# Attention and FFN on one core: another order of chunks, pairs, fills and loads, a third place for query tokens, and no copy of the input in DRAM

## The edit

The chunks are taken in natural order, and pairs in the order 6, 0, 7, 1, 5, 2, 3, 4 in the first three groups. The fills of a chunk are spread 3, 3, 4, 1 over its tiles with 3 at its end. The first loads of w_kvb and w_qb are issued ahead of the input tiles 1 to 3. A third place holds query tokens, and the tokens of the second pair are loaded during the preparation. Each output projection of the first group is added to rows loaded from x, and the copy of x to y_dram is gone. The FFN's scale is loaded and negated late, and the rotary projection of the second pair lies in slot 4.

```diff
 def chunk(c):
-    return (c + 1) % NCH
+    return c
...
+            self.cq_more = attention_only.enter_context(nc.sbuf_tensor("cq_more", [P, 2, KR, 256], F32R))
...
-        beside = [range(0, 3), range(3, 7), range(7, 10), range(10, 12)]
-        at_end = range(12, 14)
+        beside = [range(0, 3), range(3, 6), range(6, 10), range(10, 11)]
+        at_end = range(11, 14)
...
-            sp.dma_start(m.y_dram.rearrange("t p d -> (t p) d"), x).then_inc(m.y_stored, 16)
+            sp.wait_ge(cq_free, 16 * 2)
+            load_tokens(sp, m, 1)
...
             load_x(0, 0)
             pool.wait_ge(wa_loaded, 32)
+            load_kv(0, 0)
+            load_wq_rows(0)
             for t in range(1, 4):
                 load_x(0, t)
-            load_kv(0, 0)
-            load_wq_rows(0)
             load_wo_rows(0)
...
-PAIR_ORDER = [[0, 7, 1, 6, 2, 5, 3, 4]] * 3 + [[4, 7, 3, 6, 2, 5, 1, 0]]
+PAIR_ORDER = [[6, 0, 7, 1, 5, 2, 3, 4]] * 3 + [[4, 7, 3, 6, 2, 5, 1, 0]]
...
+            if s == -1 and use[0] == "pe":
+                at = 4
...
-                late = 1 if s == -1 else 3
+                late = 3
...
     yield W_SLOT, FFN, ("w_load",)
+    yield W_SLOT + 3, FFN, ("negate",)
...
-CQ_PLACE = [CQ_COUNT[s] % 2 for s in range(N_PAIR)]
+CQ_PLACE = [(0, 2, 1)[CQ_COUNT[s] % 3] for s in range(N_PAIR)]
...
             def load_y(o):
-                sp.dma_start(y[:, o % 2, :], m.y_dram[tile_of(o)]).then_inc(y_loaded[o % 2], 16)
+                source = x_v[tile_of(o)] if o < NT else m.y_dram[tile_of(o)]
+                sp.dma_start(y[:, o % 2, :], source).then_inc(y_loaded[o % 2], 16)
...
-                new = [n for n in range(s + 1, N_PAIR) if CQ_COUNT[n] == CQ_COUNT[s] + 2]
+                new = [n for n in range(s + 1, N_PAIR) if CQ_COUNT[n] == CQ_COUNT[s] + 3]
...
-                if s == 1:
+                if s == 0:
                     store_tables()
...
-            sp.dma_start(w_scale, scale_w.rearrange("(o p) -> p o", p=P), allow_slow_non_contiguous=True
-                         ).then_inc(w_loaded, 16)
...
-            sp.wait_ge(y_stored, 16)
-            load_tokens(1)
+            load_tokens(sp, m, next(n for n in range(N_PAIR) if CQ_COUNT[n] == 2))
...
-            nc.vector.memset(half, -0.5).then_inc(consts_set, 1)
-            nc.vector.memset(minus, -1.0).then_inc(consts_set, 1)
-            nc.vector.memset(epsilon, LN_EPS).then_inc(consts_set, 1)
-            dve.wait_ge(w_loaded, 16)
-            nc.vector.tensor_scalar(w_scale, w_scale, -1.0, None, ALU.mult).then_inc(consts_set, 1)
             dve.wait_ge(mask_turned, 1)
...
+                elif what == "negate":
+                    negate_scale()
```

More of the change, by code:

```diff
@@ L77, in __init__ @@
         self.bias_rows = sb("bias_rows", [P, HID])[:, :]
+        self.ffn_small = sb("ffn_small", [P, 1536])[:, :]
         self.wo = sb("wo", [P, 2, HG, HID], F32R)
@@ L99, in __init__ @@
         self.cq_free = ctx.enter_context(nc.semaphore("cq_free"))
+        self.cq_loaded = [ctx.enter_context(nc.semaphore(f"cq_loaded{n}")) for n in range(3)]
         self.y_dram = nc.dram_tensor("y_dram", (NT, P, HID), F32, kind="Internal").ap()
@@ L885, in ffn_waits_for @@
         yield PROJECTION_STEPS[-1]
+    elif what == "negate":
+        yield ("w_load",)
     elif what == "w_scale":
-        yield ("w_load",)
+        yield ("negate",)
     elif what == "w_turn":
@@ L1000, with cq_loads, cq_place, load_tokens @@
 CQ_COUNT = [sum(new_tokens(n) for n in range(s + 1)) for s in range(N_PAIR)]
-CQ_PLACE = [CQ_COUNT[s] % 2 for s in range(N_PAIR)]
-def attention_phase(nc, m, w_ffn, scale_w, bias, out):
+CQ_PLACE = [(0, 2, 1)[CQ_COUNT[s] % 3] for s in range(N_PAIR)]
+def cq_loads(count):
+    return count // 3 + (count % 3 > 0)
+def cq_place(m, s):
+    return m.cq_more[:, :, :, :] if CQ_PLACE[s] == 2 else m.cq[:, :, :, CQ_PLACE[s] * 2 * P:CQ_PLACE[s] * 2 * P + 2 * P]
+def load_tokens(sp, m, s):
+    half = pair_of(s) % 2 * 2 * P
+    sp.dma_start(stored(cq_place(m, s).rearrange("p a k n -> p (a k) n")),
+                 m.cq_dram[pair_of(s) // 2].rearrange("p (a n) -> p a n", n=512)[:, :, half:half + 2 * P]
+                 ).then_inc(m.cq_loaded[CQ_PLACE[s]], 16)
+def attention_phase(nc, m, x, w_ffn, scale_w, bias, out):
     with ExitStack() as ctx:
@@ L1034, in attention_phase @@
         x_b = [stored(part[:, :, :].rearrange("p e n -> p (e n)")) for part in (by_cos, by_sin)]
-        ffn_small = sb("ffn_small", [P, 108])
-        w_scale = ffn_small[:, 0:4]
-        half, minus, epsilon, spare = [ffn_small[:, n:n + 1] for n in range(4, 8)]
+        ffn_small = m.ffn_small
+        w_scale = m.small[:, 0:4]
+        half, minus, epsilon, spare = [m.small[:, n:n + 1] for n in range(4, 8)]
         bn_x = [ffn_small[:, 8 + 6 * b:14 + 6 * b] for b in range(4)]
@@ L1049, in attention_phase @@
         wo_loaded = sem("wo_loaded")
-        cq_loaded = [sem(f"cq_loaded{n}") for n in range(2)]
+        cq_loaded = m.cq_loaded
         y_loaded = [sem(f"y_loaded{n}") for n in range(2)]
@@ L1088, in attention_phase @@
         w_loaded = sem("w_loaded")
+        scale_loaded = sem("scale_loaded")
         bias_loaded = sem("bias_loaded")
@@ L1142, in copied_count, with cq_tokens @@
             return FIRST[it] - it + t
-        def cq_tokens(a, k, s, at, n):
-            at += CQ_PLACE[s] * 2 * P
-            return m.cq[:, a, k, at:at + n]
+        def cq_tokens(a, k, s):
+            return cq_place(m, s)[:, a, k, :]
         def q_slot(it):
@@ L1164, in attention_phase @@
         out_v = out.rearrange("(t p) d -> t p d", p=P)
+        x_v = x.rearrange("(t p) d -> t p d", p=P)
         MADE = 4
@@ L1179, in next_y @@
                 if o + 1 < N_ITER and tile_of(o + 1) != tile_of(o):
-                    sp.wait_ge(y_stored, 16 * (o + 1))
+                    if o:
+                        sp.wait_ge(y_stored, 16 * o)
                     load_y(o + 1)
@@ L1184, in next_y @@
                 if o + 1 < N_ITER and tile_of(o + 1) == tile_of(o):
-                    sp.wait_ge(y_stored, 16 * (o + 2))
+                    sp.wait_ge(y_stored, 16 * (o + 1))
                     load_y(o + 1)
@@ L1190, in load_ffn @@
                 sp.wait_ge(projected, len(PROJECTIONS))
+                sp.dma_start(w_scale, scale_w.rearrange("(o p) -> p o", p=P), allow_slow_non_contiguous=True
+                             ).then_inc(scale_loaded, 16)
                 sp.dma_start(w_rows, w_ffn.rearrange("(o p) i -> p o i", p=P)).then_inc(w_loaded, 16)
@@ L1199, in load_x @@
                     sp.wait_ge(x_scaled, u - 3)
-                sp.wait_ge(y_stored, 16 * (given["stores"] + 1))
+                sp.wait_ge(y_stored, 16 * given["stores"])
                 sp.dma_start(x_in[u % 4], m.y_dram[OUT_ORDER[u]]).then_inc(x_loaded[u % 4], 16)
@@ L1209, in next_wo @@
                 sp.dma_start(words(m.wo), m.wo_dram[group(o)]).then_inc(wo_loaded, 16)
[L1211 to L1216, removed]
             def next_tokens(u):
@@ L1224, in next_tokens @@
                     sp.dma_start(words(m.wq), m.wq_dram[group(2 * s)]).then_inc(wq_loaded, 16)
-                new = [n for n in range(s + 1, N_PAIR) if CQ_COUNT[n] == CQ_COUNT[s] + 2]
+                new = [n for n in range(s + 1, N_PAIR) if CQ_COUNT[n] == CQ_COUNT[s] + 3]
                 if new and CQ_COUNT[s + 1] > CQ_COUNT[s]:
-                    load_tokens(new[0])
+                    load_tokens(sp, m, new[0])
             def store_tables():
@@ L1297, in _ @@
                 sp.wait_ge(out_stored[b], 16 * (NT // 4))
-            sp.wait_ge(y_stored, 16 * (N_ITER - 1))
-            for n in range(2):
-                sp.wait_ge(cq_loaded[n], 16 * ((CQ_COUNT[-1] + n) // 2))
+            sp.wait_ge(y_stored, 16 * (N_ITER - 2))
+            for n in range(3):
+                sp.wait_ge(cq_loaded[n], 16 * sum(CQ_PLACE[s] == n and new_tokens(s) for s in range(N_PAIR)))
             sp.wait_ge(wq_loaded, 16 * (G - 1))
@@ L1334, in loaded @@
                 if CQ_COUNT[s]:
-                    pe.wait_ge(cq_loaded[CQ_PLACE[s]], 16 * ((CQ_COUNT[s] + 1) // 2))
+                    pe.wait_ge(cq_loaded[CQ_PLACE[s]], 16 * cq_loads(CQ_COUNT[s]))
                 if s and s % (NT // 2) == 0:
@@ L1347, in project_q @@
                             mm = pe.matmul(aux(u)[:, e * 2 * P:e * 2 * P + 2 * P], m.wq[:, a, k, h * C:h * C + C],
-                                           cq_tokens(b, k, s, 0, 2 * P), start=(n == 0), stop=(n == 3 * KR - 1))
+                                           cq_tokens(b, k, s), start=(n == 0), stop=(n == 3 * KR - 1))
                             n += 1
@@ L1557, in scale_weights @@
                 if o == 0:
-                    act.wait_ge(w_loaded, 32)
+                    act.wait_ge(w_loaded, 16)
                     act.wait_ge(consts_set, 4)
@@ L1651, in invert @@
                 b = u % 4
+                if u == 0:
+                    pool.wait_ge(consts_set, 3)
```

(9 more changed lines are left out.)

## The computation

```python
cq = rms_norm(x @ w_qa.T, q_a_ln_w)                     # 384
q = (cq @ w_qb.T)                                       # 16 heads x (128 + 64)
ckv = x @ w_kva.T                                       # 128 + 64
ckv_l = rms_norm(ckv[..., :128], kv_a_ln_w)
kv = ckv_l @ w_kvb.T                                    # 16 heads x (128 + 128)
# the last 64 of q and ckv get rotary angles (cos, sin)
scores = einsum(q_full, k_full) * scale; causal mask; softmax
out = einsum(attn, v) @ w_o.T
x = layernorm(x + out)
x = layernorm(x + x @ (ffn_w * scale_weight[:, None]).T + ffn_bias)
```

## Where the time went without the edit

| what | value |
|---|---|
| time, median of 3 (range) | 1794.01 us (1792.3 to 1794.37) |
| the profiled execution: time, span | 1790.59 us, 1788.5 us |
| TensorE busy | 1702.5 us, 95% |
| VectorE, ScalarE, GpSimd busy | 1375.1, 1124.7, 962.8 us |
| 18 to 31.2 us: TensorE busy, granted clock | 0.48 us, 0.64 |
| 31.2 to 36 us | 4.74 us, 0.58 |
| 164 to 176 us | 8.22 us, 0.82 |
| 176 to 190.5 us | 10.63 us, 0.56 |
| 190.5 to 203 us | 8.14 us, 0.98 |
| 300 to 400 us | 99.72 us, 1.00 |

### Profiler output for the unedited kernel

One profiled execution on the slowest core, in us unless ns is written; L12 is line 12 of the kernel. 1 busy time (PEld: TensorE's weight loads), 2 busy tenths in 40 slices (PEclk: granted clock), 3 DMA queues, 4 the chain that ended last, 5 costly groups with the idle time before them and its releaser, 6 DMA issues.

```text
span 1788.5 us, 27870 instructions
## 1 busy us (share of the span) xinstructions
PE 1702.5 (95%) x8729; PEld 1395.2 (78%) x8729; DVE 1375.1 (77%) x2502; ACT 1124.7 (63%) x2133; POOL 962.8 (54%) x901
## 2 busy tenths in 40 slices
PE   4997899999999999999999899999999999999986
PEld 3665778888888788888888788888888888888553
DVE  1454678888887878888888788888888988888753
ACT  2553356667666657666757566676667766766752
POOL 2320245556555545566555556566555655655864
PEclk8999899999999999999999999999999999999999
DMA  7785512121323221221322321212213111213221
GB/s 238 263 328 217 159 57 74 60 83 48 112 71 95 74 92 60 78 66 61 131 69 71 107 65 60 83 51 101 73 55 124 47 61 42 65 42 101 70 79 58
DMA packets 111943, 169.46 MB, mean 95 GB/s; under 512 B 13504, under 2 KB 84160, under 8 KB 109440
## 3 DMA queue, kind: packets, MB, share of 16 engines
q1 hardware_dynamic: 105456, 128.22, 22.3%
q10 hardware_dynamic: 1728, 24.12, 3.2%
q0 software_dynamic: 4624, 15.47, 2.7%
HBM read 104.34 MB, written 67.63 MB: 96 GB/s over the span
## 4 chain that ended last, share of the span: by engine, by line
PE 80%; DVE 3%; issue 2%; ACT 2%; DMA 2%; POOL 1%; SPq 0%; ACTq 0%; POOLq 0%; DVEq 0%
PE rows L1382 32%; PE rows L1445 7%; PE bank L1412 6%; PE bank L1415 6%; PE bank L1413 6%; PE rows L1347 5%; PE bank L1445 3%; PE bank L1347 2%; PE rows L1360 2%; PE rows L1469 2%; PE bank L1402 1%; PE bank L1360 1%; PE bank L1469 1%; PE rows L1431 1%; PE rows L1391 1%
## 5 line engine op out<-in xcount | busy, mean ns | idle before, releaser
L1641 POOL TENSOR_TENSOR split_p<-pool,split_p 128x512 fp32r<-128x512 f32 x544 | 702.5, 1293 | 503.6 <-ACT split_p L1536 503.2
L1382 PE MATMUL rows<-q_c,key_c 128*128 128x512 f32 x1632 | 475.8, 400 | 1.7 <-DVE top L1759 1.7
L1524 ACT COPY pool<-rows 128x512 f32<-128x512 f32 x480 | 281.8, 587 | 235.6 <-PE rows L1382 234.9
L1759 DVE TENSOR_TENSOR top<-rows,top 128x512 f32<-128x512 f32 x420 | 288.8, 688 | 136.6 <-ACT pool L1524 133.5
L1774 DVE TENSOR_TENSOR pool<-bank,pool 128x512 f32<-128x512 f32 x544 | 369.5, 679 | 25.5 <-PE bank L1402 25.5
L1529 ACT ACTIVATE pool<-pool 128x512 f32<-128x512 f32 x544 | 345.8, 636 | 13.8 <-DVE pool L1774 13.2
L1536 ACT CAST split_p<-pool 128x512 fp32r<-128x512 f32 x544 | 333.3, 613 | 13.3 <-PE bank L1415 13.2
L1382 PE MATMUL rows<-q_pe,key_pe 128*128 128x512 f32 x1088 | 337.2, 391 | 4.0 <-DMA q_pe<-pe_dram 4.0
L1786 DVE TENSOR_TENSOR bank<-bank,pool 128x512 f32<-128x512 f32 x480 | 330.9, 689 | 0.4 <-ACT pool L1529 0.4
L1382 PEld LDWEIGHTS rows<-q_c,key_c 128*128 128x128 f32 x1632 | 289.0, 189 | 48.7 <-DVE top L1759 3.2
L1382 PEld LDWEIGHTS rows<-q_pe,key_pe 128*128 128x128 f32 x1088 | 204.1, 188 | 49.6 <-DMA q_pe<-pe_dram 4.5
(11 more groups left out here) (181 smaller groups left out, 2065.0 us busy)
## 6 DMA issues: line engine op xcount, KB each, us to landing
cq<-cq_dram SPq DMA_DIRECT2D x30, 768.0 KB, 4.8
y<-y_dram SPq DMA_DIRECT2D x64, 256.0 KB, 3.0
q_pe<-pe_dram SPq DMA_DIRECT2D x128, 128.0 KB, 2.6
y_dram<-y SPq DMA_DIRECT2D x62, 256.0 KB, 2.0
wq_dram<-wq ACTq DMA_DIRECT2D x4, 2304.0 KB, 11.4
wo_dram<-wo ACTq DMA_DIRECT2D x4, 2048.0 KB, 10.4
pe_dram<-by_sin SPq DMA_DIRECT2D x32, 256.0 KB, 2.1
pe_dram<-by_cos SPq DMA_DIRECT2D x32, 256.0 KB, 2.1
```

The costliest lines, as they stand in the source:

```text
L1382: mm = pe.matmul(by_head(out), k, q, start=(z == 0), stop=(z == 4))
L1524: nc.scalar.copy(slot(n), SCORES[n % N_SCORES]).then_inc(scores_copied, 1)
L1641: nc.gpsimd.tensor_tensor(split_p[:, n % 2, 1, :], slot(n), stored(split_p[:, n % 2, 0, :]), ALU.subtract).then_inc(p_lo, 1)
L1759: nc.vector.tensor_tensor(out, SCORES[n % N_SCORES], slot(number(it, 0)) if t == 1 else out, ALU.max).then_inc(scores_maxed, 1)
```

## Measured

The edit saved 1.6% of the run time.

The changed kernel takes 1762.09 us (median of 4, 1760.2 to 1763.62) against 1793.15 us of the kernel before (median of 4 beside it): a ratio of 0.9836, 95% interval 0.9823 to 0.9849, or 29.4 us. The spans of the two profiled executions are 1760.5 and 1788.5 us. TensorE's busy time has hardly changed (1704.2 against 1702.5 us); what went is idle time, 56.3 us of the span in place of 86.0. In the changed kernel the score products are L1406 (before L1382), the output projection L1469 (L1445), the projections of q L1371 (L1347) and of the rotary part L1384 (L1360).

A forecast was written before the change was run, and what follows sets the result against it. TensorE was taken as the bound, busy 1702.5 of 1788.5 us, so only its idle or slow-clock time could be won. Start 13, hand-over 4 and borders 12 sum to 29: 1794 - 29 = 1765 us, range 1756 to 1777.

The forecast's parts named there:

- The hand-over: From preparation to attention: 12 us idle and about 5 of slow clock before, most causes removed; a gain of 4 us.
- The start: First loads: TensorE's 12.78 us wait for w_qb shrinks to about 2, the higher clock adds some 2; together 13 us.
- 7 us of idle time left: At the hand-over: first scores still need the rotary round trip through DRAM, without projections under it; about 7 us idle.
- scores that wait for their maxima: At the hand-over: scores run at the pace of the copies and maxima, costing a few us.
- The slow clock: At the hand-over: after the change, 3 us are still lost to TensorE's slow clock.
- The group borders: Between groups: pair 6 first hides the load of w_o, saving 5.8 us twice, 11.6 us.
- The fills of the preparation: In the preparation: moving the fills was taken as worth zero, within 4 us.
- The strongest counter-argument: Preparation and first pair: fills delay results four times, scores stall over 15 us; 1798 us if start waits; slower 0.02.

## Looking back

### Why the prediction was right, and where its steps were not

The main cause of the 29.4 us is idle time of TensorE, and the low clock behind it, at four places, and two of them carry most of it: the 4 MB copy of the input inside DRAM, which held up the first loads (12.2 us), and a short pair at the head of the second and third group, which asked for w_o before it had landed (12.4 us). The hand-over to the attention is worth 4.1 us and the spread of fills 2.3 us. Each of these was timed by itself, the copy by putting it back into the changed kernel and the others as the only part of the change. The four sum to 31.0 us, inside the interval of the whole, 27.1 to 31.7 us. The forecast was 1765 us and 29 us; measured were 1762.09 us.

- **The start, forecast 13 us.** The size was right: the changed kernel's first fills end 12.9 us earlier, 12.8 us of waiting became 1.7, and the fills behind it run at a granted clock of 1.00 (2.84 us for what took 4.80 at 0.58). The reason was half wrong, and the size came out because the change did both things at once. The forecast blamed the place of w_qb behind three input tiles as well as the copy. With the input tiles issued first again, but no copy, the kernel took 1759.87 us, no more than the changed one. With the new order, but the copy kept, it took 1773.86 us, and TensorE waited 12.56 us for input tile 1 in place of 12.78 for w_qb: the reordering only chose who waits. The 12.2 us are the difference of two ratios to the kernel before and good to some 4 us (an estimate from their intervals). The copy adds about 80 packets to the hardware queue for its 4.19 MB (5,760 packets and 6.03 MB against 5,680 and 1.84 MB in the first 32 us), some 52 KB each, while the loads from GpSimd's queue had 898 packets for 2.96 MB, 3.3 KB each. The Trainium skill, DMA: Bandwidth & Descriptors, section Queues, rings and completion order, says that each DMA engine takes turns between its queues packet by packet. By that rule a queue of large packets gets most of the bytes; the trace agrees in that w_qb needed 20.1 us from issue to landing beside the copy, 6.6 us at the same place without it, and 7.9 us when issued ahead of it. No run changed the size of the copy's packets, so that link is only argued: a copy of as many bytes in small packets might hold the loads up too.
- **The hand-over, forecast 4 us.** With the copy, the old order of loads, the old fills and the old pair order in the second and third group put back, what is left of the change took 1787.53 us, a gain of 4.1 us (2.3 to 5.7), and TensorE's waits behind the mask's product fell from 14.4 to 11.4 us. The size held, but by luck in part, as three terms missed. The forecast had 7 us of idle time left, as no projections would lie under the rotary parts' way through DRAM; in fact the second pair's q projections (2.32 and 3.19 us) lie there, since its tokens are already in SBUF, and the waits were 2.54 and 3.06 us, 5.6 in place of 7. It counted a few microseconds for scores that wait for their maxima. That wait came from another cause: VectorE builds 4.39 us of rotary tables amid the first pair's scores, and TensorE waits 4.30 us once, while the other waits for maxima come to 0.4 us. The slow clock was put at 3 us; it cost about 6, an estimate from the rows behind the three waits, where the granted clock is 0.76 (160 to 171 us) and 0.74 (177 to 190 us): a projection of 3.19 us in place of 2.32, and score products of up to 1.65 and 1.05 us in place of 0.84 and 0.62.
- **The group borders, forecast 11.6 us.** With nothing but the pair order of the second and third group changed, the kernel took 1779.1 us, 12.4 us less (9.5 to 15.2). This step held: two waits of 4.14 and 4.26 us, and twelve matmuls at 4.58 us in place of 2.91 behind each, are gone.
- **The fills of the preparation, taken as zero within 4 us.** This term was mis-sized: with the new spread alone the kernel took 1788.52 us, 2.3 us less (0.2 to 4.3), and 3.2 us less in the traces. In the changed kernel TensorE's waits for VectorE ahead of the transposes of results fell from 5.4 to 1.3 us, and those ahead of the second tile's fourth fill, 3.6 us, are gone, as this fill now lies beside the third tile. The strongest counter-argument was that three fills at the end of a chunk delay the next one by several microseconds four times, and that the long first pair stalls on its two score banks for over 15 us. The next chunk's projections waited 0.95 and 0.21 us, and all waits of the scores for maxima come to 4.7 us.

The natural chunk order, the third place for query tokens and the late scale of the FFN were timed only together, as the hand-over. The spans of the two profiled executions differ by 28.0 us where the times differ by 29.4. In them the changed kernel is 31.7 us ahead when the last group's w_o is loaded (1338.9 against 1370.6 us), and loses 3.7 us again behind it, as told below.

### What to carry to other kernels

A large copy inside DRAM is not free for being on nobody's path: count what it does to every load in flight, and drop it where the first reader can take the original. When a reordering of loads is meant to cure a wait, ask what will wait in their place. At the border of two stages, start the next one with its longest piece, so that loads released by the last piece of the old stage have time to land. On the timeline, look at a matmul with an idle time whose releaser is "issue": it can be waiting for a load, as here for w_o, issued 8.6 us ahead.

### What the runs showed of the hardware that was not expected

The same instructions at the start ran at a different pace from execution to execution: eight matmuls of the first projection took 3.70 us in the profiles of the kernel before and the changed one, and 5.20 us in the profile of the kernel before with only the spread of fills changed:

```profile
14.26 5.20 PE L346 MATMUL rows<-pool,x_t 128*128 128x512 f32 x8 [0.68 <-ACT x_t L443]
19.30 1.00 PE L354 MATMUL bank<-pool,x_t 128*128 128x64 f32 x8
20.14 0.61 PE L333 MATMUL rows<-ident,pool 128*128 128x128 f32 x4
30.53 4.75 PE L388 MATMUL bank<-pool 128*128 128x128 f32 x24 [9.78 <-DMA pool<-in_L_attn_w_qb]
```

The granted clock is 1.00 in these rows of all three profiles, so it does not show why, though weight loads of the slow one took up to 338 ns in place of 190; the cause stays open. There the wait for w_qb swallowed it (9.78 us in place of 12.78). At the end nothing does, and there the granted clock shows the cause: these eight matmuls of the FFN, behind an idle time of 1.56 us before and 1.57 after, took 5.19 us at 0.70 in the kernel before and 6.65 us at 0.54 in the changed one.

```profile
1766.14 5.19 PE L1469 MATMUL bank<-w_t,x_t 128*128 128x512 f32 x8 [1.56 <-ACT x_t L1587]
```

```profile
1736.65 6.65 PE L1493 MATMUL bank<-w_t,x_t 128*128 128x512 f32 x8 [1.57 <-ACT x_t L1611]
```

Such differences, 1.5 us at a time, add up. From the load of the last group's w_o to the end, the profile of the kernel before takes 417.9 us and that of the changed one 421.6, with the same 1875 matmuls and TensorE's waits alike. The difference lies in the last 90 us or so: 88.5 us at a granted clock of 0.95 against 92.2 us at 0.90. One kernel varies in this way too: executions of the kernel before had spans from 1786.0 us at a mean granted clock of 0.988 to 1791.9 us at 0.983. That is as much as what one part of a change brings, so differences between two profiles below some 4 us need timed rounds behind them.
